# A graph layer with a new order of work on every engine, and nodes four steps behind edges instead of five

**Profile.** How to read it: one execution, slowest core, us unless ns; L and a number is a source line. 1 busy time by engine, 2 the same in 40 slices (tenths; PEclk the granted TensorE clock), 3 DMA queues, 4 the chain that set the end, 5 groups by cost and what they waited for, 6 DMA issues and landing times. The chain is left out here.

```text
span 773.2 us, 17600 instructions
## 1 busy us (share of the span) xinstructions
PE 650.9 (84%) x3830; PEld 486.9 (63%) x3830; DVE 722.7 (93%) x3005; ACT 520.5 (67%) x1083; POOL 498.6 (64%) x449
## 2 busy tenths in 40 slices
PE   0568998898899889889889889889889889889982
PEld 0335766666676666766666666666666666666772
DVE  5355899999999999999999999999999999999996
ACT  1545786776767768777677677677668768768730
POOL 7777886666676676676776676676776677652110
PEclk9857999999999999999999999999999999999996
DMA  6446555655655655665665665565665565654432
GB/s 145 110 108 147 145 147 153 189 149 157 180 155 156 171 166 151 164 175 148 170 176 148 166 178 145 163 184 140 161 189 143 154 194 153 166 166 116 136 104 86
DMA packets 119197, 118.99 MB, mean 154 GB/s; under 512 B 48780, under 2 KB 93631, under 8 KB 119154
## 3 DMA queue, kind: packets, MB, share of 16 engines
q1 hardware_dynamic: 104884, 91.34, 40.2%
q0 software_dynamic: 12752, 26.77, 15.5%
q10 hardware_dynamic: 1518, 0.42, 0.2%
HBM read 79.77 MB, written 38.70 MB: 153 GB/s over the span
## 5 line engine op out<-in xcount | busy, mean ns | idle before, releaser
L375 POOL DMA_INDIRECT ends_in<-in_rows,end_idx x392 | 393.0, 1002 | 196.8 <-issue 175.1
L479 PE MATMUL ps_upd<-w_out,hidden_n 128*128 128x128 f32 x784 | 158.8, 307 | 66.3 <-DVE centred L638 65.8
L479 PEld LDWEIGHTS ps_upd<-w_out,hidden_n 128*128 128x128 f32 x784 | 133.4, 213 | 75.3 <-DVE centred L638 61.8
L535 ACT ACTIVATE x_norm<-x_in,minus,rstd 128x128 f32<-128x128 f32 x392 | 155.7, 484 | 4.2 <-DVE minus L761 4.2
L535 ACT ACTIVATE ends_norm<-ends_in,minus,rstd 128x128 f32<-128x128 f32 x392 | 155.6, 481 | 4.0 <-DVE minus L761 4.0
L540 ACT ACTIVATE ends_t<-ps_t 128x1024 f32<-128x1024 f32 x49 | 50.1, 1023 | 142.6 <-PE ps_f L493 142.6
L638 DVE SCALAR_TENSOR_TENSOR centred<-ps_upd,y_mean,gamma_row 128x128 f32<-128x128 f32 x392 | 134.8, 345 | 0.0
L450 PEld LDWEIGHTS ps_hid<-match,msg_in 113*128 113x128 f32 x784 | 103.0, 191 | 47.4 <-issue 47.4
L678 DVE SCALAR_TENSOR_TENSOR y_out<-centred,rstd,x_beta 128x128 f32<-128x128 f32 x392 | 129.0, 330 | 0.1
L395 POOL TENSOR_TENSOR x_beta<-x_in,beta_row 128x896 f32<-128x896 f32 x49 | 102.7, 2096 | 40.7 <-DVE y_out L678 39.8
L480 PE MATMUL ps_upd<-const_sb,h_t 128*128 128x128 f32 x392 | 116.2, 296 | 0.0
(11 more groups left out here) (79 smaller groups left out, 921.7 us busy)
## 6 DMA issues: line engine op xcount, KB each, us to landing
x_in<-in_x_steps SPq DMA_DIRECT2D x49, 512.0 KB, 5.0
out<-y_out SPq DMA_DIRECT2D x49, 512.0 KB, 2.9
msg_in<-msgs SPq DMA_DIRECT2D x392, 56.4 KB
msgs<-msg SPq DMA_DIRECT2D x49, 258.0 KB, 2.8
ends_in<-in_rows,end_idx POOLq DMA_INDIRECT x392
ends_in<-in_attr SPq DMA_DIRECT2D x49, 64.0 KB
end_idx<-in_ends SPq DMA_DIRECT2D x49, 4.0 KB
match<-in_node_vec SPq DMA_DIRECT2D x49, 4.0 KB
```

The costliest lines, as they stand in the source:

```text
L375: nc.gpsimd.indirect_dma_start(out=dst, out_offset=None, in_=rows, in_offset=bass.IndirectOffsetOnAxis(ap=end_idx[s.slot][:, t, side:side ...
L479: nc.tensor.matmul(ps_upd[:, cols(j)], hidden_n[:, cols(j)], w_out[:, :], start=j % E_TILES == 0, stop=False)
L535: return nc.scalar.activation(dst, source, function, bias=minus[was][:, c:c + 1], scale=rstd[was][:, c:c + 1])
```

**Starting point.**

| what | before |
| --- | --- |
| time, median of 3 runs | 770.95 us (770.54 to 771.78) |
| the profiled execution's own time | 775.04 us |
| its span in the profile | 773.2 us |
| VectorE (DVE) busy | 722.7 us, 93% |
| TensorE (PE) busy | 650.9 us, 84% |
| ScalarE (ACT) busy | 520.5 us, 67% |
| GpSimd (POOL) busy | 498.6 us, 64% |

**Computes.**

```python
h = relu(layernorm(x))
edge_input = concat([h[src], h[dst], edge_attr, node_vec[src], node_vec[dst]])
messages = silu(edge_input @ mW1 + mb1) @ mW2 + mb2
aggregated = segment_sum(messages, dst, num_segments=n_nodes)
u = silu(concat([h, aggregated, node_vec]) @ uW1 + ub1)
out = x + layernorm(h + u @ uW2 + ub2) * gamma + beta
```

**Change tried.** Every engine's order within a step is new. On SyncE the loads of x (now five steps ahead) and of the next edge indices come first, then the stores of the output and of the messages, and the message windows last. On GpSimd the beta addition is for the node step after next and waits for the `y_out` of its own step. On TensorE the edge work comes first; the hidden products of the nodes follow, waiting for the match matrices half by half; then the end transposes, and the update last. On ScalarE the end norms come before the node silu, the copy of the transposed ends follows the silu in the same step, and the norm of x comes last, for the node step after next. On VectorE the mean of y is taken from a sum of its own right after `y_out`, with the two match operations between, the messages are evicted and all eight tiles centred before the statistics of the ends, and the statistics of a later x are the filler of the small chain. The lag falls from five steps to four. The diff, cut to its core:

```diff
-NODE_LAG = 5
+NODE_LAG = 4
...
+                if k := it.node(5):
...
+                    load_nodes(k)
+                if (s := it.edge(2)) and not (isinstance(s.n, int) and s.n < EDGES_AHEAD):
+                    load_edges(s)
+                    load_attr(s)
+                if k := it.node(-2):
+                    wait_apart(sp, out_ready, k.n + 1, sp_passed)
+                    sp.dma_start(out_v[k.n], y_out[k.half][:, :, :]).then_inc(stored[k.half], 16)
+                if s := it.edge(-2):
+                    wait_apart(sp, dst_copied, s.n + 1, sp_passed)
+                    wait_apart(sp, msg_ready, s.n + 1, sp_passed)
+                    sp.dma_start(msgs_v[s.n], msg[s.slot][:, :, :]).then_inc(msg_stored[s.slot], 16)
                 if k := it.node(1):
                     wait_apart(sp, hidden_n_summed, k.n - 1, sp_passed)
                     sp.dma_start(match[k.half][WINDOW:WINDOW + 1, :, :], coord_v[k.n]).then_inc(coord_loaded[k.half], 16)
...
-                        if near := it.edge(-3):
-                            wait_apart(sp, msg_stored[near.slot], 16 * (near.fills4 + 1), sp_passed)
...
-                if (s := it.edge(2)) and not (isinstance(s.n, int) and s.n < EDGES_AHEAD):
-                    load_edges(s)
-                    load_attr(s)
-                if k := it.node(-2):
-                    wait_apart(sp, out_ready, k.n + 1, sp_passed)
-                    sp.dma_start(out_v[k.n], y_out[k.half][:, :, :]).then_inc(stored[k.half], 16)
-                if k := it.node(4):
-                    load_nodes(k)
-                if s := it.edge(-2):
-                    wait_apart(sp, dst_copied, s.n + 1, sp_passed)
-                    wait_apart(sp, msg_ready, s.n + 1, sp_passed)
-                    sp.dma_start(msgs_v[s.n], msg[s.slot][:, :, :]).then_inc(msg_stored[s.slot], 16)
...
-                new, near, done = it.edge(0), it.node(1), it.node(-2)
...
-                if near:
...
+                if later:
+                    pool.wait_ge(x_loaded[later.slot], 16 * (later.fills4 + 1))
...
-                    if done:
-                        wait(pool, out_ready, done.n)
-                    nc.gpsimd.tensor_tensor(x_beta[near.slot][:, 0:POOL_TILES, :], x_in[near.slot][:, 0:POOL_TILES, :],
+                    wait(pool, out_ready, later.n - RING + 1)
+                    nc.gpsimd.tensor_tensor(x_beta[later.slot][:, 0:POOL_TILES, :], x_in[later.slot][:, 0:POOL_TILES, :],
...
                 near, k, own, e = it.node(1), it.node(0), it.edge(-1), it.edge(-2)
-                if k:
...
-                    pe.wait_ge(match_ready, 2 * k.n + 2)
...
-                        if j % E_TILES == 0:
-                            bank = slice(j * P, j * P + E_STEP)
-                            nc.tensor.matmul(ps_hid[:, bank], w_node[:, :], h_t[k.half][:, bank], start=True, stop=False)
-                        ends_bank = j % E_TILES == E_TILES - 1
...
-                    last.then_inc(hidden_n_summed, 1)
                 if e:
...
                 if k:
-                    pe.wait_ge(hidden_n_ready, k.n + 1)
+                    pe.wait_ge(x_copied, k.n + 1)
...
                     for j in range(N_TILES):
                         if j % E_TILES == 0:
...
+                            bank = slice(j * P, j * P + E_STEP)
+                            nc.tensor.matmul(ps_hid[:, bank], w_node[:, :], h_t[k.half][:, bank], start=True, stop=False)
+                            pe.wait_ge(match_ready, 2 * k.n + 1 + j // E_TILES)
+                        ends_bank = j % E_TILES == E_TILES - 1
+                        last = nc.tensor.matmul(ps_hid[:, cols(j)], msg_in[k.half][0:WINDOW + 1, j, 0:H], match[k.half][0:WINDOW + 1, j, :],
...
+                    last.then_inc(hidden_n_summed, 1)
                 if own:
...
+                if k:
+                    pe.wait_ge(hidden_n_ready, k.n + 1)
+                    for j in range(N_TILES):
+                        if j % E_TILES == 0:
+                            wait(pe, centred_ready, 2 * k.n - 1 + j // E_TILES)
+                        nc.tensor.matmul(ps_upd[:, cols(j)], hidden_n[:, cols(j)], w_out[:, :], start=j % E_TILES == 0, stop=False)
...
+                        if j % E_TILES == E_TILES - 1:
+                            last.then_inc(update_summed, 1)
...
-                near, k, own, e = it.node(1), it.node(0), it.edge(-1), it.edge(-2)
+                later, near, k, own, e = it.node(2), it.node(1), it.node(0), it.edge(-1), it.edge(-2)
...
-                if e:
-                    act.wait_ge(ends_transposed, e.n + 1)
-                    wait(act, hidden_e_summed, e.n)
-                    nc.scalar.activation(ends_t[:, :], ps_t[:, :], ACT.Relu)
-                    nc.scalar.activation(feat_t[:, :], ps_f[0:FEAT, :], ACT.Copy).then_inc(ends_copied, 1)
-                if near:
-                    act.wait_ge(rstd_ready, 2 * it.stats_before())
-                    act.wait_ge(x_loaded[near.slot], 16 * (near.fills4 + 1))
-                    wait(act, x_transposed, near.n - 1)
-                    for j in range(N_TILES):
-                        last = norm(x_norm[near.half][:, j, :], x_in[near.slot][:, j, :], 2 * E_TILES + j, ACT.Relu)
-                    last.then_inc(x_norm_ready, 1)
-                if k:
-                    act.wait_ge(hidden_n_summed, k.n + 1)
-                    wait(act, update_summed, 2 * k.n)
-                    nc.scalar.activation(hidden_n[:, :], ps_hid[:, :], ACT.Silu, bias=node_bias[:, :]).then_inc(hidden_n_ready, 1)
                 if e:
                     act.wait_ge(hidden_e_summed, e.n + 1)
...
-                if own:
-                    act.wait_ge(edge_loaded[own.slot], (own.fills4 + 1) * 16)
-                    wait(act, msg_stored[own.slot], 16 * own.fills4)
-                    nc.scalar.activation(msg[own.slot][:, :, H:H + 1], end_idx[own.slot][:, :, 1:2], ACT.Copy).then_inc(dst_copied, 1)
...
+                if k:
+                    act.wait_ge(hidden_n_summed, k.n + 1)
+                    wait(act, update_summed, 2 * k.n)
+                    nc.scalar.activation(hidden_n[:, :], ps_hid[:, :], ACT.Silu, bias=node_bias[:, :]).then_inc(hidden_n_ready, 1)
+                if own:
+                    act.wait_ge(ends_transposed, own.n + 1)
+                    wait(act, hidden_e_summed, own.n)
+                    nc.scalar.activation(ends_t[:, :], ps_t[:, :], ACT.Relu)
+                    nc.scalar.activation(feat_t[:, :], ps_f[0:FEAT, :], ACT.Copy).then_inc(ends_copied, 1)
+                if later:
+                    act.wait_ge(rstd_ready, 2 * it.stats_before())
+                    act.wait_ge(x_loaded[later.slot], 16 * (later.fills4 + 1))
+                    wait(act, x_transposed, later.n - 1)
+                    for j in range(N_TILES):
+                        last = norm(x_norm[later.half][:, j, :], x_in[later.slot][:, j, :], 2 * E_TILES + j, ACT.Relu)
+                    last.then_inc(x_norm_ready, 1)
...
-                nxt, near, prev, done = it.node(2), it.node(1), it.node(-1), it.node(-2)
+                ahead, nxt, later, k, prev, done = it.node(4), it.node(3), it.node(2), it.node(0), it.node(-1), it.node(-2)
...
+                    if not k:
...
+                def x_stat(n, j):
+
+                    if not n:
+                        return
+                    if j == 0:
+                        dve.wait_ge(x_loaded[n.slot], 16 * (n.fills4 + 1))
+                    last = V.bn_stats(stats[:, X_AT + j, :], x_in[n.slot][:, j, :])
+                    if j == N_TILES - 1:
+                        last.then_inc(x_stats, 1)
...
                 for j in range(N_TILES):
                     if prev:
                         if j % HALF == 0:
                             dve.wait_ge(update_summed, 2 * prev.n + 1 + j // HALF)
                         last = V.bn_stats(stats[:, Y_AT + j, :], ps_upd[:, j * P:(j + 1) * P])
+                        if j == N_TILES - 1:
+                            last.then_inc(y_stats, 1)
                     finish(j)
-                if nxt:
-                    dve.wait_ge(x_loaded[nxt.slot], 16 * (nxt.fills4 + 1))
-                    for j in range(N_TILES):
-                        last = V.bn_stats(stats[:, 2 * E_TILES + j, :], x_in[nxt.slot][:, j, :])
+                if prev:
+                    dve.wait_ge(y_stats, prev.n + 1)
+                    V.tensor_tensor(y_sum[:, :], stats[:, Y_AT:, 1], stats[:, Y_AT:, 4], ALU.add).then_inc(y_mean_ready, 1)
+                match_nodes(0)
+                if prev:
+                    dve.wait_ge(y_mean_ready, 2 * prev.n + 1)
+                    V.tensor_scalar(y_mean[:, :], y_sum[:, :], 0.5, None, ALU.mult).then_inc(y_mean_ready, 1)
+                match_nodes(1)
+                evict_messages()
+                for j in range(N_TILES):
+                    centre(j)
                 if new:
```

(154 more changed lines are left out.)

4 lines of the change are left out of this document (removed).

**After the run.** The edit cost 6.7% of the run time.

| | before | after |
| --- | --- | --- |
| median | 771.33 us (769.17 to 773.09, 10 runs) | 822.29 us (819.09 to 827.93, 10 runs) |
| ratio | | 1.0667, 95% interval 1.064 to 1.0695 |
| the profiled execution's own time | 775.04 us | 818.53 us |
| its span in the profile | 773.2 us | 815.6 us |
| VectorE busy | 722.7 us | 733.1 us |

A forecast was written before the change was run, and what follows sets the result against it. The prediction took VectorE to bound the kernel, busy 99.52 of 100 us. It summed 771 + 34 (hold by GpSimd) - 10 (shorter lag) = 795, said 790 us as part of the hold may be hidden, range 748 to 812.

The forecast's parts named there:

- The time of a step: VectorE in the kernel before: 18 steps between the beta additions at 409.55 and 657.23, 13.76 us each.
- the forecast's main term: VectorE held by GpSimd's addition: 14.4 to 15.0 us a step, over 45 joint steps about +34 us.
- The hold behind y_out: GpSimd's addition, starting about 0.14 us after y_out, holds VectorE's y sum and match operations 1.5 to 2.2 us.
- The undisturbed step: VectorE's step without GpSimd's hold: 12.85 us after the change, against 12.70 us before; hardly any work moved off VectorE.
- The lag: Shorter lag takes one filling and one draining step away and adds a joint one: about -10 us.
- The strongest way to the other side: Addition hardly holds match operations; TensorE and ScalarE loop sets 13.4 us a step, near 745 us; chance of faster 0.30.

**Why the prediction was wrong.**

**The outcome and its main cause.** The kernel went from 771.33 to 822.29 us, 10 us beyond a range that ended at 812; the direction was as forecast. The main cause, and what carried it out of the range, is that VectorE stands still for about 3 us at each of the eight jumps back to the start of its four-step loop: 25.0 us in the trace, 26.9 of the 51 us by experiment. The forecast had no term for the jumps. This is its first failed step: it put them at nothing. The change didn't touch the jump. It put 72 more unrolled instructions ahead of VectorE's loop and made the loop 14 longer (350), and there its code is fetched anew at each pass: 71 instruction packets in place of 30. With nothing but 52 idle instructions put ahead of the loop, the changed kernel took 795.37 us, 26.9 us less, with no stops and 31 packets. The old kernel, with 84 put ahead of its unchanged loop, got stops and 71 packets and took 780.58 us. The rest of the slowdown, 24 us, is the new order, which costs 35 us at equal lag, less 12 us for the shorter lag.

The packets' times in the traces show the fetching itself. The old kernel moved none from 160 to 640 us. The changed one moved five of 8 KB in each pass of the loop, at 427.12, 429.58, 437.22, 460.40 and 480.21 us in one of them; the first lies inside the stop of 425.96 to 429.08. With the 52 idle instructions there was none from 173 to 660 us.

The Trainium skill, "Runtime: NRT & Kernel Launch", section "Instruction fetch mechanics", says that a taken branch whose target isn't in the current 2-page window forces a fetch before execution can go on, with pages of 16 KiB, or 256 instructions. The stops and packets agree with the first part. The size of the page doesn't fit here. Eight places ran: loops of 336 instructions begun at place 325 and 329, of 350 at 449 and of 352 at 449 had no stops; 336 at 409 and 350 at 397, 529 and 533 had them. No offset of blocks of 256 sorts these. Blocks of 128, of which a loop may touch three, do (an estimate from eight places; smaller blocks fit as well). A move by 132 is then nearly one whole block, which would be why it kept every stop.

**The time of a step.** The forecast divided the time between two additions, 247.68 us, by 18 steps. There are 17: 14.57 us a step and not 13.76. This is the second failed step, and it made the forecast's main term. Against the 12.70 us of a step that no addition disturbs, 14.57 means that GpSimd's addition held VectorE for 1.9 us a step in the kernel before, and not 1.1. The forecast's 14.4 to 15.0 us for the changed kernel would have been -8 to +19 us over 45 steps against that, and not the +34 us that it put in its sum. (Against its own 13.76 us they give +29 to +56, so that 34 isn't the low end that it was called.)

**The hold behind y_out.** Forecast: an addition right behind y_out holds VectorE 1.5 to 2.2 us instead of 1.1, hence +34 us. The place was right (0.14 us behind y_out at 400.23), and so was the size, 1.87 us; but 1.91 us were lost before too. In the joint steps, those with work on edges and nodes, this term is zero. With the addition cut from seven tiles to one, the old order fell to 714.17 us and the new one, stops included, to 747.19 us from 821.33. That is 15.6 us more than the old order gained, about half of it outside the joint steps; why filling and draining pay more for the long addition was not tried. The Trainium skill, "SBUF — State Buffer", section "Who interferes with whom", says that a VectorE instruction with two SBUF inputs contends with a GpSimd instruction that reads SBUF, and that issue order decides who blocks. The trace agrees with the first: s_sub, 0.20 us when nothing holds it, lasted 1.44 us in the old order and ended with the addition. And the additions took up to 2.64 us where a match operation was already running, against 2.10 us before.

**The undisturbed step.** Forecast at 12.85 us against 12.70 for a step without its hold. It came out at 15.03 - 1.87 = 13.16 us against 14.60 - 1.91 = 12.69 us. The separate y_sum is 0.16 us of it. Most of the rest stands at operations whose forerunner has just been issued: rstd and minus, which had the eviction and a match operation between and behind them, take 0.41 us together instead of 0.19, and the y statistics behind them 0.13 us more. That this is latency which nothing covers any more is read from the order; no run tried it. Over 44 joint steps 0.43 us are 19 us, where the forecast had about 7.

**The lag.** Forecast -10 us, measured -11.9 us (795.37 us with four steps, 807.26 us with five, both without stops). The run with five shows 5.0 us of VectorE's idle time at the place of its 93 idle instructions, which the run with four and 52 of them doesn't, so the lag may be worth somewhat less, and the new order may cost somewhat less.

**Why the sum of the forecast looked near.** Without the stops the changed kernel takes 795.37 us, and the forecast's sum was 795. That is luck. Its terms were not those that ran: a hold that didn't grow stood in for an order that costs 35 us at equal lag. Of these the longer joint step explains 19. Of the remaining 16, about 12 lie in the draining steps, which have no edge work left: from the first step without gathers to the last y statistics the old kernel takes 51.47 us and the new order with a lag of five 63.14 us. In that stretch (726 to 790 us) VectorE's waits of the new order are these, against 1.0 us in all in the old kernel's:

```profile
DVE stats L713 <- PE ps_upd L498: 5.6, 3, 3.1
DVE match L669 <- DMA msg_in<-msgs: 3.1, 2, 2.7
```

It waits for TensorE's update and for the message windows. Which link of that chain is to blame was not tried.

**The strongest way to the other side** was a faster kernel, near 745 us, with a step of 13.4 us that the loop of TensorE and ScalarE would set. It never came near: without stops VectorE is busy 98.26 of 100 us, so that loop doesn't bind.

**What to carry to other kernels.**

A reordering that seems to touch only the order can move a hardware loop to where its code no longer stays loaded. Look for "issue" gaps once for each pass of the loop, and at the count of instruction packets, and try some tens of idle instructions ahead of the loop before judging the order; two displacements are needed, as one may land on an equivalent place. Count the steps between two marks before dividing. And when a small operation is held by another engine, compare the hold summed over a whole step in both versions: moved to another instruction it costs the same.

**What the runs showed of the hardware.**

- A jump back cost VectorE 2.9 to 3.6 us where its loop of 350 instructions had to be fetched again, and 1.8 to 3.3 us with the loop of 336. Each time the kernel moved 71 or 72 instruction packets instead of 30 to 32, about five more for each of eight jumps.
- With 52 instructions that wait for nothing, placed in filling steps, an identical computation took 26.9 us less (822.29 to 795.37 us).
- A GpSimd addition held a VectorE instruction with a single SBUF input too: y_mean, a scalar operation on 128x8 elements, lasted 2.05 us beside it, against 0.17 us without.
